# Probabilities of the first eight tiles normalised and subtracted on GpSimd instead of VectorE

### Which function is being tuned?

```python
def _sdpa_over_heads(q, k, v):
    scores = jnp.einsum('bsnd,bsmd->bsnm', q, k) / HEAD_DIM ** 0.25
    aw = jax.nn.softmax(scores, axis=-1)
    return jnp.einsum('bsnm,bsme->bsne', aw, v)
...
attn1 = _sdpa_over_heads(q1, k1, v)
attn2 = _sdpa_over_heads(q2, k2, v)
lam = jnp.exp(jnp.sum(lambda_q1 * lambda_k1)) - jnp.exp(jnp.sum(lambda_q2 * lambda_k2)) + LAMBDA_INIT
a = attn1 - lam * attn2
rms = jax.lax.rsqrt(jnp.mean(a * a, axis=-1, keepdims=True) + EPS)
a = (a * rms * ln_w + ln_b) * (1.0 - LAMBDA_INIT)
...
x = x + a.reshape(b, s, E) @ Wo
x = x + _L0_ffn_ref(_layernorm(x, axis=-1), L0_ffn_w_gate, L0_ffn_c_fc, L0_ffn_c_proj)
```

### What does the change do?

For tiles 0 to 7 GpSimd now does `prob_normalise` and `prob_difference` ahead of each head product; VectorE still does them from tile 8 on. On GpSimd the difference is two instructions (a scaling in place, then an addition) where VectorE has one. GpSimd waits once for lambda, and VectorE waits for the eighth `w_att` before its first normalisation.

```diff
+        FILL_TILES = 8
...
+        def prob_normalise(eng, t):
+            b = t % 2
+            past(eng, prec_ready, t)
+            eng.tensor_tensor(p_norm[b][:, :, :].rearrange("p c (n m) -> p (c n) m", m=H), probs[b][:, :, :],
+                              p_rec[b][:, :].unsqueeze(2).to_broadcast([P, 2 * H, H]), ALU.mult).then_inc(pnorm_ready, 1)
+
+        def prob_difference(eng, t):
+            b = t % 2
+            past(eng, pnorm_ready, t)
+            past(eng, multiplied, t, 2)
+            if eng is nc.vector:
+                eng.scalar_tensor_tensor(out=w_att[b][:, :, :].rearrange("p n m -> p (n m)"),
+                                         in0=p_norm[b][:, 1, :], scalar=neg_lam[:, :], in1=p_norm[b][:, 0, :],
+                                         op0=ALU.mult, op1=ALU.add).then_inc(w_ready, 1)
+            else:
+                eng.tensor_scalar(p_norm[b][:, 1, :], p_norm[b][:, 1, :], neg_lam[:, :], None, ALU.mult).then_inc(second_scaled, 1)
+                past(eng, second_scaled, t)
+                eng.tensor_tensor(w_att[b][:, :, :].rearrange("p n m -> p (n m)"), p_norm[b][:, 0, :], p_norm[b][:, 1, :],
+                                  ALU.add).then_inc(w_ready, 1)
...
+                if i < FILL_TILES:
+                    if i == 0:
+                        pool.wait_ge(lam_chain, 4)
+                    prob_normalise(pool, i)
+                    prob_difference(pool, i)
                 if 0 <= i < LAST_V:
                     head_products(pool, i)
...
-                dve.wait_ge(lam_chain, 4)
...
-                if live(i - 3):
-                    prob_normalise(i - 3)
+                if FILL_TILES <= i - 3 < NT:
+                    dve.wait_ge(w_ready, FILL_TILES)
+                    prob_normalise(nc.vector, i - 3)
...
-                if live(i - 3):
-                    prob_difference(i - 3)
+                if FILL_TILES <= i - 3 < NT:
+                    prob_difference(nc.vector, i - 3)
```

More of the change, by code:

```diff
@@ L178, in build_block @@
         wqk_loaded, wv_loaded, x_first, w_loaded, wo_loaded = (sem(n) for n in "wqk_loaded wv_loaded x_first w_loaded wo_loaded".split())
-        consts, pool_chain = sem("consts"), sem("pool_chain")
+        consts, pool_chain, second_scaled = sem("consts"), sem("pool_chain"), sem("second_scaled")
         lam_chain, lam_ready, bias_chain = sem("lam_chain"), sem("lam_ready"), sem("bias_chain")
@@ L1031, in prob_sum @@
                 nc.vector.tensor_reduce(p_sum[b][:, :], probs[b][:, :, :], AX_X, ALU.add).then_inc(psum_ready, 1)
[L1033 to L1045, removed]
             def scale_a(t):
```

### What does the profiler show before the change?

How to read it: one execution, slowest core, us unless ns; L and a number is a source line. 1 busy time by engine, 2 the same in 40 slices (tenths; PEclk the granted TensorE clock), 3 DMA queues, 4 the chain that set the end, 5 groups by cost and what they waited for, 6 DMA issues and landing times. The chain is left out here.

```text
span 690.2 us, 13025 instructions
## 1 busy us (share of the span) xinstructions
PE 642.3 (93%) x3714; PEld 520.4 (75%) x3714; DVE 524.1 (76%) x1173; ACT 490.0 (71%) x1697; POOL 517.3 (75%) x302
## 2 busy tenths in 40 slices
PE   8799999999999999999999995189999999999990
PEld 5478777877777787777778774178898898889880
DVE  4999999999999999999999994224465456455430
ACT  2688988998898898889889996425555455465440
POOL 4666699989988998999989987445567576676553
PEclk9999999999999999999999999599999999999996
DMA  6991122231222222111101101133555664764443
GB/s 200 346 359 43 48 101 71 79 108 71 89 92 78 95 78 86 64 40 61 32 2 32 32 2 31 32 95 108 85 136 120 116 144 83 156 140 67 69 51 34
DMA packets 57838, 63.46 MB, mean 92 GB/s; under 512 B 7449, under 2 KB 53630, under 8 KB 57776
## 3 DMA queue, kind: packets, MB, share of 16 engines
q1 hardware_dynamic: 42416, 45.66, 20.4%
q0 software_dynamic: 15360, 17.08, 14.2%
HBM read 27.57 MB, written 43.78 MB: 103 GB/s over the span
## 5 line engine op out<-in xcount | busy, mean ns | idle before, releaser
L235 POOL TENSOR_TENSOR v_prod<-w_att,v_sb 128x2048 f32<-128x2048 f32 x62 | 233.5, 3767 | 27.3 <-DVE w_att L1043 17.2
L438 POOL DMA_INDIRECT slot_table<-rows,g_slot x128 | 130.0, 1016 | 39.0 <-issue 30.9
L473 POOL DMA_INDIRECT out_dram<-y_sb,e_tok x64 | 99.5, 1555 | 64.4 <-ACT y_sb L707 49.6
L1003 DVE TENSOR_TENSOR qk_prod<-bank_qk,k_sb 128x2048 f32<-128x2048 f32 x64 | 145.8, 2279 | 1.9 <-ACT k_sb L520 1.9
L1010 DVE TENSOR_REDUCE bank_s<-qk_prod 128x128 f32<-128x2048 f32 x64 | 146.2, 2284 | 0.1
L821 PE MATMUL bank_a<-ident,v_prod 128*128 128x128 f32 x1024 | 122.3, 273 | 2.7 <-POOL v_prod L235 2.6
L821 PEld LDWEIGHTS bank_a<-ident,v_prod 128*128 128x128 f32 x1024 | 115.6, 141 | 10.5 <-POOL v_prod L235 3.2
L798 PE MATMUL bank_qk<-wqkv,xT 128*128 128x512 f32 x256 | 121.7, 598 | 0.1
L798 PEld LDWEIGHTS bank_qk<-wqkv,xT 128*128 128x128 f32 x256 | 47.3, 189 | 34.7 <-issue 30.6
L809 PE MATMUL bank_v<-wqkv,xT 128*128 128x265 f32 x256 | 67.9, 388 | 1.9 <-ACT v_sb L556 1.9
L698 ACT CAST h_hi<-hidden 128x512 fp32r<-128x512 f32 x48 | 29.9, 622 | 55.9 <-DVE hidden L1250 55.9
(11 more groups left out here) (179 smaller groups left out, 1439.7 us busy)
## 6 DMA issues: line engine op xcount, KB each, us to landing
slot_table<-fill SPq DMA_DIRECT2D x8, 1056.0 KB, 13.6
xe<-slot_table SPq DMA_DIRECT2D x16, 528.0 KB
out_dram<-x_ring SPq DMA_DIRECT2D x16, 512.0 KB
x_ring<-in_L_attn_x_dram SPq DMA_DIRECT2D x15, 512.0 KB, 3.7
w<-in_L_ffn_c_fc_dram SPq DMA_DIRECT2D x8, 768.0 KB
w<-in_L_ffn_c_proj_dram SPq DMA_DIRECT2D x8, 384.0 KB
slot_table<-rows,g_slot POOLq DMA_INDIRECT x128
out_dram<-fill SPq DMA_DIRECT2D x1, 1024.0 KB, 12.1
```

Source lines behind the costliest of these rows:

```text
L235: eng.tensor_tensor(v_prod[b][:, :, :].rearrange("p m (n e) -> p m n e", n=H), w_att[b][:, :, :].rearrange("p n m -> p m n").unsqueeze(3). ...
L438: pool.indirect_dma_start(out=table, out_offset=bass.IndirectOffsetOnAxis(ap=g_slot[g % SLOT_BUFS][:, j, k:k + 1], axis=0), in_=rows[:, r, ...
L473: pool.indirect_dma_start(out=out, out_offset=bass.IndirectOffsetOnAxis(ap=e_tok[n % 2][:, k:k + 1], axis=0), in_=y_sb[n % 2][:, k, :], in ...
L1003: nc.vector.tensor_tensor(qk_prod[b][:, :].rearrange("p (n m f) -> p n m f", n=H, m=H), q4, k4, ALU.mult).then_inc(qk_multiplied, 1)
```

### How long did it take before?

| | before |
|---|---|
| median of 3 runs | 693.71 us (691.66 to 693.86) |
| the profiled execution | 692.06 us, span 690.2 us |
| first and last q-k product on VectorE (L1003, 64 of them) start at | 11.8 and 404.0 us |
| idle time of VectorE before those 64 | 1.9 us, once |
| VectorE busy in the stretch 200 to 300 us | 99.72 us |
| GpSimd busy in the stretch 200 to 300 us | 90.58 us |
| TensorE instructions in 60 to 70, 70 to 80, 200 to 300 us | 57, 66, 575 |
| head product (L235) on GpSimd | 3767 ns each, 62 of them |
| indirect store (L438) on GpSimd | 1016 ns each, 128 of them |

### Did it help?

The edit hardly moved the run time (+0.27%).

The changed kernel takes 693.98 us (median of 41 runs, 692.63 to 695.72) against 692.2 us for the kernel before (42 runs taken beside them, 689.96 to 694.29). The ratio is 1.0027, 95% interval 1.0022 to 1.0033: slower by 1.9 us (1.5 to 2.3). I had forecast 690.7 us. The profiled executions have spans of 690.2 us before and 692.8 us after, 2.6 us apart, at a mean granted clock of 0.975 and 0.973.

The account below looks back on a forecast made before the run. The prediction took VectorE to bound the attention stage, first tiles included. Taking the normalisation and the difference out of eight steps was to save 8 x 0.38 = 3.0 us, giving 690.7 us, range 689.0 to 693.3 us.

Parts of the forecast that it names:

- VectorE sets the pace: Attention stage, first tiles included: VectorE runs without gaps and bounds it, so 3.0 us taken from it shortens the kernel.
- The size of the relief: VectorE, eight steps: normalisation and difference cost 0.19 us each by distance to the next start, 8 x 0.38 = 3.0 us.
- The strongest way to a slower result: GpSimd's chain delays the first head product by 1.3 us, carried through all tiles: 695.0 us; slower by over 0.3%, chance 0.06.
- GpSimd's capacity: GpSimd, first tiles: about 1.3 us added, pitch 5.1 us against VectorE's 5.3, so it keeps up and tile 7 is ready.

### Why was the prediction wrong?

**"VectorE sets the pace", the step that failed.** I read from a VectorE without gaps that 3.0 us taken from it would come off the end. TensorE, once it had begun to sum the head products (its "head sums"), had none either: from 110 to 404 us it was busy all 294.00 us. A step took it 6.24 us in the first tiles, while VectorE's took 5.71 us, so there VectorE was not the one to wait for. I had dismissed TensorE because it issued 66 instructions in one 10 us stretch and 57.5 in others, but the instructions of such a step last from 0.11 to 0.43 us from start to start, and such a count says nothing of saturation. The distance between two passes of the same instruction would have said it. With tiles 1 to 7 on GpSimd and tile 0 on VectorE, so that VectorE is relieved and nothing starts late, the kernel was level with before: ratio 1.0002 (0.9991 to 1.0013), and VectorE waited 2.7 us for exponentials that ScalarE delivers at TensorE's pace.

**The size of the relief, too large as well.** I had taken 0.38 us a tile, the sum of two distances of 0.19 us. With both instructions gone the subtraction follows directly on the maxima that it needs and starts 0.31 us behind them, not 0.20, so that the step became shorter by 0.27 us (0.52 instead of 0.79 us from the maxima to the sum of the products). For tile 0, where the two lambda instructions stand between, it was 0.39 us: 2.3 us for eight tiles instead of 3.0. It didn't matter here, since the relief was not on the path.

**What made it slower: the first head product starts late.** TensorE waits for it with nothing else to do, and its unbroken run of work begins there. On VectorE the step from lambda to the head product of tile 0 was 0.61 us; on GpSimd, with three dependent instructions in front, it is 1.74 us. Those 1.13 us are not made up later: with the slow clock kept away (below) the profiled kernel's first head sum started 1.21 us later than before and its span was 1.1 us longer. With only tile 0 moved to GpSimd the kernel took 694.24 us against 691.8 us (ratio 1.0035, 1.0024 to 1.0047), about as slow as with all eight moved (1.0027); with tile 0 alone kept on VectorE the loss was gone. Preparing tile 0 on GpSimd is thus the main cause, shown from both sides. The late start by itself costs at least 1.1 us; the clock, below, is what else comes with it.

**The strongest way to a slower result was nearly right.** I had named the late first head product, at 1.3 us and a time of 695.0 us from the older median of 693.71, as the way the kernel could end slower, and gave "slower by over 0.3%" a chance of 0.06. The delay took place, at 1.13 us, but I had its carrier wrong. I thought of GpSimd's small slack in the steady stretch; it was TensorE that carried the delay, from its first head sum on. And I treated it as the unlikely case because VectorE's relief of 3.0 us seemed to outweigh it, when no gain from it could be measured.

**GpSimd's capacity, right.** Estimated were 1.3 us for the added work and a pitch of 5.1 us; measured 1.45 us and 5.13 and 5.14 us (26.71 to 31.84, 37.83 to 42.97) where it did not wait. VectorE did not wait for tile 7 at the handing back, and the 3.8 us that it waited for another engine in 20 to 110 us were all for exponentials.

**The clock, which I had not considered.** In the profiled execution of the change TensorE idled 3.58 us before its first head sum and was granted half its clock, 1.2 instead of 2.4 GHz, for some 4 us, at a cost of 1.37 us. The two profiles differ by 1.30 us of late start and these 1.37 us. A gap filled with matmuls whose result is overwritten kept the clock up in the changed kernel and took 1.5 us off the profiled span.

How often it happens can be estimated from the mean granted clock of the single executions. One drop lowers this mean by about 0.0024 (0.88 instead of 1.00 in the 14 us from 26 to 40 us, of 692). The mean over the 43 executions of the changed kernel on record is 0.9730, over twelve with its gap filled 0.9754, a whole drop apart: nearly every execution of the changed kernel has it. With tile 0 alone moved it is 0.9727, with tiles 1 to 7 moved, where nothing starts late, 0.9750. So the drop comes mostly with the late start. The kernel before has 0.9755, 0.9744 and 0.9753 in the three series beside the experiments and 0.9758 with its gap filled, so a share of about 0.1 to 0.6 of its executions has it. As an estimate the clock then accounts for 0.4 to 0.9 of 1.37 us, or 0.5 to 1.2 us of the 1.9 us between the medians, and with the 1.13 us of the late start the sum is 1.7 to 2.4 us. The estimate is rough, for another stretch at 0.50, around 435 to 450 us, is longer in some executions than in others. The medians alone don't settle it: the filled gap gave 1.0025 (1.0016 to 1.0034) in the changed kernel, no less than the change itself and rather more than the 1.0016 that 1.13 us would give, and 0.9989 (0.9978 to 1.0000) in the kernel before. The exact share of the clock stays open.

The Trainium skill, "TensorE: Matmul & The Clock Gate", section "What's actually happening", calls the number of matmuls that run at the slow clock "run-variable" for one and the same kernel. No kernel here was profiled in two executions, but the single executions of the kernel before, with mean granted clocks from 0.972 to 0.977, fit that. Between kernels, a gap of 2.63 us left the clock at 1.00, and gaps of 2.42 us (twice) and 1.91 us were followed by 0.50.

**Two engines in balance, likely but not shown.** Taking 1.8 us from TensorE alone, by leaving one of eight heads out of the head sums of tiles 0 to 7, gave 1.0005 (0.9995 to 1.0016). VectorE needed 392.3 us from its first to its last q-k product without a wait in the first tiles, as before (392.2). But that profiled execution also had the slow clock (1.38 us), and it took 1.4 us longer than before in what follows the last head sum, which has nothing to do with the balance; only 0.25 us of waiting is seen on TensorE. Taking work from both engines gave 0.9988 (0.9978 to 0.9998), about half of what I expected, again with the slow clock in the profiled execution. That neither engine alone is the limit is what the medians of these two and of VectorE's relief say together; how much a joint relief is worth is not settled.

### What carries over to other kernels?

When one engine has no gaps, look whether another has none either: compare the distance between two passes of the same instruction on each engine, not counts or busy shares. Here the engine with the shorter distance in the first tiles was working off what lay ready, and no gain from relieving it could be measured. Work moved in the filling of a pipeline must stay off the path to the first item of the engine that sets the pace: leave the first tile where its latency is least. And what an instruction costs by the distance to the next start need not come back when it is taken out, if its neighbours depend on each other.

### What I had not expected of the hardware

A single idle gap of 1.91 to 3.68 us on TensorE was followed by a granted clock of 0.50 in five of the eight profiled executions at hand. Each of them then took 1.36 to 1.38 us longer up to the head sum of tile 6 than the kernel before, once the shorter head sums of two of them are allowed for. The other three, with a gap of 2.63 us, or with the gap filled down to 0.63 and 0.79 us, kept 1.00. Gap length did not separate these single executions: 2.63 us was harmless once where 1.91 us was not. Over many executions it seems to matter: by the mean granted clocks above, nearly every execution with a gap of 3.6 to 3.7 us has the drop, and a minority with 2.42 us (0.9750). That is an estimate from means, for in these the gap itself was seen in one execution each.
